# Two-layer transformer kernel on one core: a 128x4 high part of the block maximum, and the end of the first expert tiles in another order

## The chip, the core and the metric

One NeuronCore of a Trainium2 chip runs the whole program. The time is the device time of one execution in microseconds; less is better. The engines are TensorE (PE, with its weight loads as PEld), VectorE (DVE), ScalarE (ACT), GpSimd (POOL) and SyncE (SP, which issues DMAs).

## What is computed

Two layers over x of 2 x 1024 tokens of width 128. Each adds an attention-like part and a mixture of 8 experts to x:

```python
x = L0_attn_token_embeddings
xn = _layernorm(x, axis=-1)
x = x + _L0_attn_ref(xn, ...) + _L0_ffn_ref(xn, ...)
xn = _layernorm(x, axis=-1)
x = x + _L1_attn_ref(xn, ...) + _L1_ffn_ref(xn, ...)
```

The first layer's expert part sends each token to the expert with the largest gate (`h = gelu(xf @ w1)`, `y = h @ w2`). The second layer's attention takes, for each token and head, a softmax over 16 x 16 pairs of earlier tokens:

```python
A = jnp.einsum('bshd,bsjhd,bskhd->bshjk', Q, K_win, Kp_win) / jnp.sqrt(jnp.float32(D))
...
P = jax.nn.softmax(A.reshape(b, s, H, W1 * W2), axis=-1).reshape(b, s, H, W1, W2)
Z = jnp.einsum('bshjk,bsjhd,bskhd->bshd', P, V_win, Vp_win)
out = Z.reshape(b, s, OUT_DIM) @ Wo.T + x
```

## The kernel before

Each engine has its own instruction stream, written out by hand; they meet only through semaphores. Two stages matter here.

**The first expert tiles ("m0").** Tokens are sorted by expert into 24 tiles of 128 (`MTILES`). For tile n, PE transposes the tile (L1516), DVE copies it out of PSUM with an affine (`transposed`, L2075), PE makes the hidden products (L1522), ACT applies the gelu (L1058), PE makes the results (L1532), DVE copies them (`results`, L2072), and POOL sends them to memory with an indirect DMA (`send`, L680). In DVE's step i the order is `transposed(i+1)`, `results(i-1)`, then a function `beside_m0(i)` that hangs other work there. In steps 0 to 15 it adds the other parts of the layer to x; from step `RESULTS_AT` it adds the expert results. Those come back from memory in four quarters (semaphores `results_in0` to `results_in3`). SP issues the loads of quarters 0 and 1 once the first 15 tiles are stored, and those of 2 and 3 once all 24 are. `add_results(c)` adds quarter c (L2090, 128x512) and takes its statistics (L2092, four BN_STATS); `stats1(0)` (L2099 to L2104, six small operations) makes the variances of batch 0 from them. POOL raises them to the power -1/2 (L693 to L695, between two of its sends, at `n == MTILES - 3`), and with that DVE (`norms1(0)`, L2128) and ACT (L1108) write half each of the normalized rows of batch 0. PE turns these (L1569) and goes on to the projections of the second layer. Batch 1 follows in the same way, with `add_results(2)`, `add_results(3)` and `stats1(1)` on DVE; SP loads the second layer's expert weights behind the results.

**The second layer's attention.** 128 blocks (`BLOCKS`) of 16 tokens of one batch each. For block n PE runs masks (L1636) and scores (L1648) into one of three pairs of PSUM banks, then the shift of block n-2 (L1669), the turned maxima of block n-1 (L1661) and the value products of block n-3 (L1685). DVE runs `key_max(n)` (L2181: maxima over 1024 scores a row), `max_parts(n-1)` (L2192, L2196, L2197) and `times_values(n-3)` (L2210). ACT runs the exponential (L1153), spreads keys (L1145) and copies sums (L1162); POOL makes the products of queries and keys (L812), spreads values (L820) and adds up sums (L830 to L835). After every 16 blocks DVE also runs `quotients` (L2218 RECIPROCAL, L2219). `max_parts` makes nM, the negative maximum of 32 columns for each of 4 key groups (128x4, in PSUM), spreads it over 128 columns, and writes two bf16 parts that sum to it: `hi_of_low` is the rounded value on some rows and zero on the others (a factor `low_part` for each row), `mparts` is the rest.

Of the kernel before, what the change touches and what calls it, by code (L numbers as in the profile page):

```python
# [34 lines left out]
P = 128  # L35
# [16 lines left out]
HG = 4  # L52
# [37 lines left out]
RESULTS_AT = 19  # L90
# [93 lines left out]
def build(nc, ctx, a, out):  # L184
# [155 lines left out]
    hi_of_low = sb("block_max_hi_of_low_rows", [P, 2, HG, WIN], BF16)  # L340
# [278 lines left out]
    def _(pool):  # L619
# [35 lines left out]
        def send_results(tag):  # L655
# [32 lines left out]
            for n in range(FIRST_TILE[tag], FIRST_TILE[tag] + MTILES):  # L688
                send(n // XR, n % XR)
                if n == MTILES - 3:  # L690
                    L = lnb[:, 0]
                    pool.wait_ge(sem("ln_var"), B + 2)
                    chain(pool.tensor_scalar(L[:, 3], L[:, 3], 1.0 / D, LN_EPS, ALU.mult, ALU.add), st)  # L693
                    chain(pool.tensor_tensor(L[:, 6], L[:, 3], minus_half[:, 0:MT], ALU.pow), st)
                    pool.tensor_tensor(L[:, 1], L[:, 0], L[:, 6], ALU.mult).then_inc(sem("ln_scale"), 1)  # L695
                if n == FIRST_TILE["m1"] + LOOP_FROM["m1"] - 2:
                    pool.wait_ge(sem("ln_var"), B + 2 + B)
                    chain(pool.tensor_scalar(col[:, 3, :], col[:, 3, :], 1.0 / D, LN_EPS, ALU.mult, ALU.add), st)
                    pool.tensor_tensor(col[:, 3, :], col[:, 3, :], minus_half[:], ALU.pow).then_inc(sem("ln_scale"), 1)
# [494 lines left out]
    def _(pe):  # L1194
# [400 lines left out]
        for k in range(VPB):  # L1595
            values_and_gate(k)
        setup_product("Wkp", 0)
# [123 lines left out]
    def _(dve):  # L1721
# [363 lines left out]
        def add_results(c):  # L2085
# [4 lines left out]
            chain(dve.tensor_tensor(x_tok[:, v, :], x_tok[:, v, :], tmp_tok[:, v, :], ALU.add), st)  # L2090
            for t in range(4 * c, 4 * c + 4):
# [15 lines left out]
        def beside_m0(i):  # L2107
# [3 lines left out]
            elif RESULTS_AT <= i < RESULTS_AT + QH:  # L2111
                add_results(i - RESULTS_AT)
                if i == RESULTS_AT + QH - 1:
                    stats1(0)

        tile_copies(TileCopies(dve, "m0", times_one, ln2_affine), FIRST_TILE["m0"], 0, "m0", beside=beside_m0)

        def norms1(b):
# [11 lines left out]
            last.then_inc(sem("xn1_ready"), 1)  # L2130

# [17 lines left out]
        norms1(0)  # L2149
        take_logits(0)  # L2150
        add_results(2)
        add_results(3)
# [32 lines left out]
        def max_parts(n):  # L2185
# [10 lines left out]
            chain(dve.tensor_scalar(hi_of_low[:, two], spread_nM, low_part[:], None, ALU.mult), st)  # L2196
            dve.tensor_tensor(mparts[:, two], spread_nM, hi_of_low[:, two], ALU.subtract) \  # L2197
# [118 lines left out]
```

## Time and profile before

| | |
|---|---|
| time, median of 3 runs | 988.48 us (986.4 to 992.54) |
| the profiled execution | 990.46 us, of which span 988.7 us |
| PE busy | 899.5 us (91%) |
| DVE busy | 809.3 us (82%) |
| ACT busy | 616.8 us (62%) |
| POOL busy | 454.8 us (46%) |
| mean granted TensorE clock | 0.946 |

The span runs from the first to the last instruction. Busy shares are means over stages with different limits: the m0 stage ends near 514 us, and the block loop of the second attention runs from about 549 to 907 us. A row of the timeline has its start, its duration, the engine, the line and the operation; idle time ahead of it and what ended that stand in brackets.

### The profile page before, as it was taken

Reading aid. Unit: us, or ns where it says so; the run is one execution under the profiler, and the core shown is the slowest. Engines: PE = TensorE matmul, PEld = TensorE weight load, DVE = VectorE, ACT = ScalarE, POOL = GpSimd, SP = SyncE. Lnnn points to the kernel's source line nnn. Section 1 sums busy time; section 2 is a strip of 40 time slices with the busy share of each in tenths; the row PEclk is TensorE's granted clock in tenths of the full one; section 3 lists DMA queues with packets and bytes.
Section 4 is the critical chain, followed back from the end, with each engine's and each line's share of the span. In section 5 each row is a group of like instructions: output and inputs, shape, how many; then the busy total and the mean of one; then the engine's idle time right before and its main releaser. Section 6 shows DMA issues by size and latency. Waiting matters only on the chain.

```text
span 988.7 us, 21855 instructions
## 1 busy us (share of the span) xinstructions
PE 899.5 (91%) x7985; PEld 451.9 (46%) x7985; DVE 809.3 (82%) x1733; ACT 616.8 (62%) x936; POOL 454.8 (46%) x722
## 2 busy tenths in 40 slices
PE   4879999999999999987987899999999999997983
PEld 2312222222222223477974455555555555553973
DVE  6588999999999997474735888899899998996576
ACT  7656777777777777631355566565666656564941
POOL 3033000100001002343541499997878778786594
PEclk9578999999999999976998999999999999998997
DMA  3334821020212000152227111100000000001113
GB/s 89 100 90 115 144 80 53 23 73 6 70 33 75 2 2 3 38 162 55 65 77 221 34 36 35 36 29 27 25 26 27 24 27 24 27 19 34 39 41 104
DMA packets 71148, 54.12 MB, mean 55 GB/s; under 512 B 8931, under 2 KB 65235, under 8 KB 71043
## 3 DMA queue, kind: packets, MB, share of 16 engines
q1 hardware_dynamic: 67971, 47.25, 17.7%
q0 software_dynamic: 3072, 5.48, 1.8%
q8 instruction: 65, 1.06, 0.4%
q14 instruction: 40, 0.33, 0.1%
HBM read 38.73 MB, written 13.69 MB: 53 GB/s over the span
## 4 chain that ended last, share of the span: by engine, by line
PE 67%; DVE 11%; POOL 10%; issue 6%; ACT 3%; DMA 1%; POOLq 1%; SPq 1%; DVEq 0%; ACTq 0%
PE ps L1320 13%; PE ps L1303 11%; PE ps L1685 9%; PE ps L1270 8%; PE ps L1648 8%; PE ps L1661 3%; PE ps L1636 3%; DVE mx_halves L1846 2%; PE ps L1669 2%; PE ps L1522 2%; PE ps L1532 2%; POOL arena L830 1%; DVE z_and_den L2218 1%; POOL arena L812 1%; DVE key_max L2181 1%
## 5 line engine op out<-in xcount | busy, mean ns | idle before, releaser
L1846 DVE TENSOR_REDUCE mx_halves<-ps 128x1 f32<-128x512 f32 x512 | 328.6, 686 | 24.1 <-PE ps L1270 20.7
L1027 ACT ACTIVATE arena<-ps 128x1024 f32<-128x1024 f32 x256 | 248.1, 1021 | 96.0 <-PE ps L1303 96.0
L2181 DVE TENSOR_REDUCE key_max<-ps 128x64 f32<-128x1024 f32 x128 | 156.5, 1224 | 26.1 <-PE ps L1648 18.6
L1320 PE MATMUL ps<-arena 128*32 128x512 f32 x1024 | 137.2, 608 | 0.0
L1153 ACT ACTIVATE arena<-ps 128x1024 f32<-128x1024 f32 x128 | 131.1, 1024 | 9.7 <-PE ps L1669 7.8
L1303 PE MATMUL ps<-arena 123*128 123x512 bf16 x512 | 135.3, 387 | 0.1
L1648 PE MATMUL ps<-arena 64*128 64x256 f32 x1024 | 132.0, 377 | 1.1 <-POOL arena L812 1.0
L1162 ACT ACTIVATE xnT_and_red<-ps 128x256 f32<-128x256 f32 x128 | 49.2, 384 | 130.5 <-DVE xnT_and_red L2210 130.5
L731 POOL CAST max_parts<-neg_max 128x16 bf16<-128x16 f32 x16 | 3.1, 193 | 268.5 <-DVE neg_max L1835 268.5
L1270 PE MATMUL ps<-arena 48*128 48x512 bf16 x512 | 103.0, 403 | 12.8 <-DVE mx_halves L1846 10.8
L1648 PEld LDWEIGHTS ps<-arena 64*128 64x128 f32 x1024 | 97.7, 187 | 10.2 <-ACT arena L1145 2.4
L1270 PEld LDWEIGHTS ps<-arena 48*128 48x128 bf16 x512 | 24.6, 93 | 168.6 <-DVE mx_halves L1846 154.7
L830 POOL TENSOR_TENSOR arena<-xnT_and_red 128x512 f32<-128x512 f32 x64 | 81.3, 1270 | 6.8 <-ACT xnT_and_red L1162 6.8
L1685 PE MATMUL ps<-arena 128*32 128x256 f32 x1024 | 81.1, 387 | 2.3 <-ACT xnT_and_red L1162 1.8
L1685 PE MATMUL ps<-arena,quad_rows 128*32 128x256 f32 x1024 | 81.4, 383 | 0.0
L812 POOL TENSOR_TENSOR arena<-arena 128x512 f32<-128x512 f32 x64 | 69.3, 1083 | 9.1 <-DVE arena L2136 9.1
L820 POOL TENSOR_TENSOR arena<-arena,quad_rows 128x256 f32<-128x256 f32 x64 | 46.7, 729 | 51.6 <-PE ps L1685 46.6
L680 POOL DMA_INDIRECT m_results<-arena x48 | 50.3, 1047 | 39.8 <-DVE arena L2072 34.2
L1303 PEld LDWEIGHTS ps<-arena 123*128 123x128 bf16 x512 | 40.5, 99 | 61.3 <-ACT arena L1027 23.0
L1145 ACT ACTIVATE arena<-arena,head_columns 128x256 f32<-128x256 f32 x128 | 63.0, 499 | 0.1
L1522 PE MATMUL ps<-arena 128*128 128x128 f32 x384 | 55.6, 290 | 5.4 <-DVE arena L2072 4.5
L1669 PE MATMUL ps<-spread_max,block_max_parts 64*128 64x512 bf16 x256 | 49.0, 378 | 11.4 <-DVE block_max_parts L2197 11.4
(322 smaller groups left out, 1323.9 us busy)
## 6 DMA issues: line engine op xcount, KB each, us to landing
arena<-v_padded SPq DMA_DIRECT2D x128, 64.0 KB
arena<-in_L_ffn_w SPq DMA_DIRECT2D x2, 2048.0 KB, 9.0
arena<-in_L_ffn_w SPq DMA_DIRECT2D x16, 256.0 KB, 6.7
m_tokens_sorted<-xnT_and_red SPq DMA_DIRECT2D x2, 1548.0 KB, 16.2
arena<-m_tokens_sorted SPq DMA_DIRECT2D x48, 64.5 KB, 1.9
arena<-q_parts SPq DMA_DIRECT2D x32, 96.0 KB
arena<-q_parts SPq DMA_DIRECT2D x80, 32.0 KB
arena<-k_parts SPq DMA_DIRECT2D x24, 96.0 KB
```

Of the source, the lines that this page charges most:

```text
L812: pool.tensor_tensor(qk[:, p % PRING], q.unsqueeze(3).broadcast_to([P, B, TB, W]), kw, ALU.mult) \
L830: chain(pool.tensor_tensor(sum8, of[:, :, 0:8], of[:, :, 8:16], ALU.add), st)
L1027: act.activation(probs[:, k % 2, 2 * pair:2 * pair + 2, :], ps[:, 2 * pair:2 * pair + 2, :], ACT.Exp, scale=SCALE) \
L1153: act.activation(wprobs[:, n % 2].rearrange("p g s j -> p (g s j)"), ps[:, 2 * (n % SRING):2 * (n % SRING) + 2, :].rearrange("p a n -> p ( ...
L1270: pe.matmul(ps[:, ring_bank(r + half), :], Qs[side, slot, (qh * HG + h) * CH + q * P:(qh * HG + h) * CH + (q + 1) * P], keys[side, slot, a ...
L1303: mm = pe.matmul(ps[:, SC + h, :], Ks[0:SK, slot, h * T + m * P:h * T + (m + 1) * P], Qs[0:SK, slot, (qh * HG + h) * CH:(qh * HG + h + 1) ...
L1320: mm = pe.matmul(ps[32 * h:32 * h + 32, YB, :], Vg[:, G % RING, m, h, :], probs[:, n % 2, h, :], start=m == 0, stop=m == MT - 1)
L1522: m = pe.matmul(ps[:, 1 + u % ER, f * P:(f + 1) * P], wcur[:, u % ER, f * P:(f + 1) * P], xsT[:, u % ER, :], start=True, stop=True)
L1648: mm = pe.matmul(ps[:, 2 * (n % SRING) + x, g2 * TB * W:(g2 + 1) * TB * W], kdiag[side, c % 2, i, g2 * HG * WIN:(g2 + 1) * HG * WIN], qk[s ...
L1685: mm = pe.matmul(ps[32 * g:32 * g + 32, SUMS, part * TB * W:(part + 1) * TB * W], lhs, wprobs[:, n % 2, g].rearrange("p s j -> p (s j)"), ...
L1846: dve.tensor_reduce(mxh[:, X % 2, i % 2, i // 2:i // 2 + 1], ps[:, ring_bank(r), :], AX, ALU.max, negate=True).then_inc(sem("ring_taken"), 1)
L2181: dve.tensor_reduce(cmax[:, n % 2].rearrange("p (g s) -> p g s", s=TB), ps[:, t:t + 2, :].rearrange("p a (g s j) -> p (a g) s j", s=TB, j= ...
```

## The change

`hi_of_low` becomes 128x4 a block instead of 128x128: DVE's multiplication (L2196) reads and writes 4 columns, and the subtraction (L2197) reads the result spread over 32 columns for each of the 4, as it already reads nM.

The statistics leave `add_results` for a function `results_stats` of their own. In the m0 tiles, step 18 adds quarter 0, step 19 takes its statistics, step 20 adds quarter 1, step 21 takes its statistics and runs `stats1(0)`, and step 22 runs `norms1(0)`; before, step 19 did quarter 0, step 20 quarter 1 and `stats1(0)`, and `norms1(0)` stood behind the last tile. POOL's power stands behind the send of tile 20 and not of tile 21. PE waits for the copy of tile 23 ahead of the first key projection, since the projection's PSUM bank held a result.

```diff
-RESULTS_AT = 19
+RESULTS_AT = 18
...
-    hi_of_low = sb("block_max_hi_of_low_rows", [P, 2, HG, WIN], BF16)
+    hi_of_low = sb("block_max_hi_of_low_rows", [P, 2, HG], BF16)
...
-                if n == MTILES - 3:
+                if n == MTILES - 4:
...
             values_and_gate(k)
+        pe.wait_ge(sem("tile_ys_ready"), FIRST_TILE["m0"] + MTILES)
         setup_product("Wkp", 0)
...
             chain(dve.tensor_tensor(x_tok[:, v, :], x_tok[:, v, :], tmp_tok[:, v, :], ALU.add), st)
+
+        def results_stats(c):
+
             for t in range(4 * c, 4 * c + 4):
                 last = dve.bn_stats(stats[:, t, :], x_tok[:, t, :])
             chain(last, st)
...
-            elif RESULTS_AT <= i < RESULTS_AT + QH:
-                add_results(i - RESULTS_AT)
-                if i == RESULTS_AT + QH - 1:
+            elif RESULTS_AT <= i < RESULTS_AT + 2 * QH:
+                c, by = divmod(i - RESULTS_AT, 2)
+                if by == 0:
+                    add_results(c)
+                else:
+                    results_stats(c)
+                if i == RESULTS_AT + 2 * QH - 1:
                     stats1(0)
-
-        tile_copies(TileCopies(dve, "m0", times_one, ln2_affine), FIRST_TILE["m0"], 0, "m0", beside=beside_m0)
+            elif i == RESULTS_AT + 2 * QH:
+                norms1(0)
...
-        norms1(0)
         take_logits(0)
-        add_results(2)
-        add_results(3)
+        for c in range(QH, NCH):
+            add_results(c)
+            results_stats(c)
         stats1(1)
...
-            chain(dve.tensor_scalar(hi_of_low[:, two], spread_nM, low_part[:], None, ALU.mult), st)
-            dve.tensor_tensor(mparts[:, two], spread_nM, hi_of_low[:, two], ALU.subtract) \
+            chain(dve.tensor_scalar(hi_of_low[:, two], nM, low_part[:], None, ALU.mult), st)
+            dve.tensor_tensor(mparts[:, two], spread_nM,
+                              hi_of_low[:, two].unsqueeze(2).broadcast_to([P, HG, WIN]), ALU.subtract) \
                 .then_inc(sem("win_mparts"), 1)
```

VectorE's order from the copy of tile 18 to the end of the m0 tiles, before. L2075 takes a turned tile, L2072 a result, L2090 and L2092 are an addition and its statistics, L2128 is `norms1(0)`, `arena` holds the tiles:

```order
357 L2072 TENSOR_SCALAR arena<-ps 128x128
358 L2090 TENSOR_TENSOR x_tok<-x_tok,tmp_tok 128x512
359 L2092 BN_STATS stats<-x_tok 128x6 x4
360 L2075 TENSOR_SCALAR arena<-ps,col_L_ffn_ln_w,col_L_ffn_ln_b 128x128
361 L2072 TENSOR_SCALAR arena<-ps 128x128
362 L2090 TENSOR_TENSOR x_tok<-x_tok,tmp_tok 128x512
363 L2092 BN_STATS stats<-x_tok 128x6 x4
364 L2099 TENSOR_TENSOR first_norm_columns<-stats 128x8
```

and the end of that stretch before:

```order
370 L2075 TENSOR_SCALAR arena<-ps,col_L_ffn_ln_w,col_L_ffn_ln_b 128x128
371 L2072 TENSOR_SCALAR arena<-ps 128x128
372 L2075 TENSOR_SCALAR arena<-ps,col_L_ffn_ln_w,col_L_ffn_ln_b 128x128
373 L2072 TENSOR_SCALAR arena<-ps 128x128 x3
374 L2128 TENSOR_SCALAR xn_tok<-x_tok,first_norm_columns 128x128 x4
```

The same engine after the change (its lines are numbered a little higher: L2076, L2073, L2091, L2096, L2136), from the copy of tile 17:

```order
355 L2073 TENSOR_SCALAR arena<-ps 128x128
356 L2091 TENSOR_TENSOR x_tok<-x_tok,tmp_tok 128x512
357 L2076 TENSOR_SCALAR arena<-ps,col_L_ffn_ln_w,col_L_ffn_ln_b 128x128
358 L2073 TENSOR_SCALAR arena<-ps 128x128
359 L2096 BN_STATS stats<-x_tok 128x6 x4
360 L2076 TENSOR_SCALAR arena<-ps,col_L_ffn_ln_w,col_L_ffn_ln_b 128x128
361 L2073 TENSOR_SCALAR arena<-ps 128x128
362 L2091 TENSOR_TENSOR x_tok<-x_tok,tmp_tok 128x512
363 L2076 TENSOR_SCALAR arena<-ps,col_L_ffn_ln_w,col_L_ffn_ln_b 128x128
364 L2073 TENSOR_SCALAR arena<-ps 128x128
365 L2096 BN_STATS stats<-x_tok 128x6 x4
366 L2103 TENSOR_TENSOR first_norm_columns<-stats 128x8
```

and its end after the change:

```order
371 L2108 SCALAR_TENSOR_TENSOR first_norm_columns<-first_norm_columns 128x8
372 L2076 TENSOR_SCALAR arena<-ps,col_L_ffn_ln_w,col_L_ffn_ln_b 128x128
373 L2073 TENSOR_SCALAR arena<-ps 128x128
374 L2136 TENSOR_SCALAR xn_tok<-x_tok,first_norm_columns 128x128 x4
375 L2073 TENSOR_SCALAR arena<-ps 128x128 x2
```

An addition and its statistics now have a tile's two copies between them, the six small operations stand behind the copy of tile 20 instead of tile 19, and the four normalizations stand ahead of the copies of tiles 22 and 23 instead of behind them.

GpSimd's order around the power, the change's difference (L680 is the send of one tile, L693 to L695 are the power's three operations):

```order
-L680 DMA m_results<-arena 5120x128 x22
+L680 DMA m_results<-arena 5120x128 x21
 L693 TENSOR_SCALAR first_norm_columns<-first_norm_columns 128x8
 L694 TENSOR_TENSOR first_norm_columns<-first_norm_columns,minus_half 128x8
 L695 TENSOR_TENSOR first_norm_columns<-first_norm_columns 128x8
-L680 DMA m_results<-arena 5120x128 x2
+L680 DMA m_results<-arena 5120x128 x3
```

One send, that of tile 21, has moved from ahead of the power to behind it.

## Rows read from the trace of the kernel before

**Rows 1.** The page's chain that ended last: shares of the span by engine

```profile
PE 67%; DVE 11%; POOL 10%; issue 6%; ACT 3%; DMA 1%; POOLq 1%; SPq 1%; DVEq 0%; ACTq 0%
```

**Rows 2.** Waits, 549 to 907 us: engine line <- releaser: us in total, times, longest

```profile
PEld ps L1669 <- DVE block_max_parts L2197: 15.5, 9, 3.1
...
DVE key_max L2181 <- PE ps L1648: 18.6, 61, 0.9
```

**Rows 3.** Timeline around one DVE stall of the block loop: start us, us, engine line op

```profile
763.46 1.23 DVE L2181 TENSOR_REDUCE key_max<-ps 128x64 f32<-128x1024 f32 x1
...
765.85 1.74 DVE L2218 RECIPROCAL z_and_den<-z_and_den 128x256 f32<-128x256 f32 x1
...
768.02 1.21 DVE L2181 TENSOR_REDUCE key_max<-ps 128x64 f32<-128x1024 f32 x1
...
770.40 1.21 DVE L2181 TENSOR_REDUCE key_max<-ps 128x64 f32<-128x1024 f32 x1
...
773.35 1.23 DVE L2181 TENSOR_REDUCE key_max<-ps 128x64 f32<-128x1024 f32 x1 [0.49 <-PE ps L1648]
...
784.03 1.23 DVE L2181 TENSOR_REDUCE key_max<-ps 128x64 f32<-128x1024 f32 x1 [0.25 <-PE ps L1648]
```

**Rows 4.** Timeline, first expert tiles' end (idle before and releaser in brackets)

```profile
494.58 1.43 SPq L420 DMA_DIRECT2D tmp_tok<-m_results  x2
...
499.89 0.68 DVE L2090 TENSOR_TENSOR x_tok<-x_tok,tmp_tok 128x512 f32<-128x512 f32 x1
...
502.07 0.30 PE L1516 MATMUL ps<-ident,arena 128*128 128x128 f32 x1 [0.40 <-DVE arena L2075]
...
502.75 0.87 DVE L2092 BATCH_NORM_STATS2 stats<-x_tok 128x6 f32<-128x128 f32 x4
...
503.16 1.06 PE L1532 MATMUL ps<-arena 128*128 128x128 f32 x8
...
504.31 0.17 DVE L2104 SCALAR_TENSOR_TENSOR first_norm_columns<-first_norm_columns 128x8 f32<-128x8 f32 x1
...
507.13 0.29 DVE L2072 TENSOR_SCALAR arena<-ps 128x128 f32<-128x128 f32 x1 [1.43 <-PE ps L1532]
...
507.69 0.97 POOL L680 DMA_INDIRECT m_results<-arena  x1 [1.46 <-DVE arena L2072]
...
508.70 0.21 POOL L693 TENSOR_SCALAR first_norm_columns<-first_norm_columns 128x8 f32<-128x8 f32 x1
...
510.98 1.22 DVE L2128 TENSOR_SCALAR xn_tok<-x_tok,first_norm_columns 128x128 f32<-128x128 f32 x4 [0.57 <-POOL first_norm_columns L695]
...
512.48 0.98 POOL L680 DMA_INDIRECT m_results<-arena  x1 [0.30 <-issue]
...
514.84 0.36 SPq L420 DMA_DIRECT2D tmp_tok<-m_results  x1
...
518.59 0.68 DVE L2090 TENSOR_TENSOR x_tok<-x_tok,tmp_tok 128x512 f32<-128x512 f32 x1
```

**Rows 5.** Loads of the last two results quarters (tile tmp_tok, 514 to 516 us)

```profile
DMA to landing us min/median/max: 2.6/2.9/3.1
```

**Rows 6.** DVE groups: line op, tiles, shapes xcount, busy us, mean ns, idle before

```profile
L2181 DVE TENSOR_REDUCE key_max<-ps 128x64 f32<-128x1024 f32 x128 | 156.5, 1224 | 26.1 <-PE ps L1648 18.6
...
L2196 DVE TENSOR_SCALAR block_max_hi_of_low_rows<-ps,low_part_rows 128x128 bf16<-128x128 f32 x128 | 44.9, 351 | 4.5
...
L2197 DVE TENSOR_TENSOR block_max_parts<-ps,block_max_hi_of_low_rows 128x128 bf16<-128x128 f32 x128 | 37.3, 292 | 4.4
```

**Rows 7.** DVE groups of other places, same columns as the last

```profile
L1753 DVE TENSOR_SCALAR tmp_tok<-tile_start,ps 128x16 int32<-128x16 f32 x1 | 0.2, 239 | 0.0
...
L1984 DVE TENSOR_SCALAR tiles_past_first_run<-count_from,run_ends 128x24 f32<-128x24 f32 x1 | 0.3, 340 | 0.0
...
L1915 DVE TENSOR_TENSOR chosen<-route,columns 128x128 bf16<-128x128 f32 x1 | 0.7, 682 | 0.0
```

**Rows 8.** Busy us (instructions) of PE, PEld, DVE, ACT, POOL, then PEclk, DMA, GB/s

```profile
520.00:530.00 10.00, 6.29 (x23) 4.34 (x22) 4.99 (x20) 5.84 (x12) 0.58 (x4) 0.72 1.06 332
```

More of the change, by code:

```diff
@@ L2130, in norms1 @@
             last.then_inc(sem("xn1_ready"), 1)
+        tile_copies(TileCopies(dve, "m0", times_one, ln2_affine), FIRST_TILE["m0"], 0, "m0", beside=beside_m0)
         def setup_dve(name, c):
```

## The prediction

> **What bounds the kernel now.** I read the page's chain that ended last first, since shares of busy time mix stages. PE holds 67% of it, DVE 11%, POOL 10% [rows 1]. The change touches two places, so each is read by itself.
>
> In the block loop of the second attention I read the waits in both directions. DVE's `key_max` waited 61 times for PE's scores, 18.6 us in all; PE's shift waited only 9 times for DVE's `block_max_parts`, but 15.5 us in all [rows 2]. So most blocks are PE's, and DVE is late a few times by much. The timeline shows when. `key_max` starts are 4 blocks apart at 773.35 and 784.03, both behind a wait for PE: 10.68 / 4 = 2.67 us a block, PE's pace [rows 3]. Where DVE does not wait, from 768.02 to 770.40, it needs 2.38 us [rows 3]. DVE thus has 2.67 - 2.38 = 0.29 us to spare in a block, and idles it away ahead of `key_max` (26.1 us / 128 = 0.20 a block, [rows 6]). Once in 16 blocks `quotients` stands in between: from its start at 765.85 to the next `key_max` at 768.02 are 2.17 us. From 763.46 to 773.35 are three blocks in 9.89 us, against 3 x 2.67 = 8.01: a stall of 1.88 us [rows 3]. The code has 8 quotients, the last behind the loop, so 7 such stalls.
>
> At the end of the first expert tiles the timeline gives a serial chain. Statistics from 502.75 and the six small operations to 504.31 + 0.17 = 504.48 are on DVE; then POOL, which had first to send tile 21 (507.69, 0.97 us), starts the power at 508.70; DVE's normalization starts at 510.98 [rows 4]. So the variances lie ready for 4.2 us, while POOL waits for a tile and sends it. All of the second layer waits for these rows.
>
> **The change, part by part.**
>
> *The power ahead of the send of tile 21.* What is new first is when the variances are there. PE's results of tile 20 run from 503.16 for 1.06 us; the transposition ahead of them had waited 0.40 us for DVE, which was busy with the first addition and its statistics [rows 4]. With addition and statistics in different steps that wait goes, so they end at 503.16 + 1.06 - 0.40 = 503.82. DVE's copy takes 0.29 us at most (the copy at 507.13); say it gives way after 0.2. Then come four statistics and the six operations, by before's rows 504.48 - 502.75 = 1.73 us: variances at about 505.8, so 1.3 us later than before. POOL has sent tile 20 by then (copy to send 507.69 - 507.13 = 0.56, send 0.97: 503.85 + 0.56 + 0.97 = 505.4). The power and its way to DVE took 510.98 - 508.70 = 2.28: `norms1(0)` starts at 505.84 + 2.28 = 508.1 and not 510.98, 2.9 us earlier. PE's own last results would end about 509.3 by the same shift, and its turning of the rows starts behind DVE's four normalizations (1.22 us) at 509.4, so PE does not hold them up.
>
> *What is queued behind them.* DVE's copies of tiles 22 and 23 stand behind the wait for the power, and POOL's sends of 21 to 23 with them; SP's loads of results quarters 2 and 3 wait for those sends, and SP's expert weights behind the loads. The copies come at 508.1 + 1.2 = 509.3 and 509.6; tile 22 is sent at 509.3 + 0.56 = 509.9, tile 23 some 1.2 us later, at 511.1, against 512.48 [rows 4]. The load follows 514.84 - 512.48 = 2.36 behind it, at 513.5, and lands 2.6 us later [rows 4, 5]: 516.1. DVE's addition of quarter 2, before at 518.59, would be due at 518.59 - 2.9 = 515.7. So the load is late next, and takes back 0.4 to 0.5: from here on the chain is **2.4 us** earlier. Two additions of a tile's size go with one answer: the addition of quarter 0 one step earlier finds its data (issued 494.58, at most 3.1 us to land: 497.7, against 499.89 less a step of some 1.8 to 2 us), and costs a few tenths that PE's products cover; if that cover were gone it would cost those tenths once. PE's new wait for tile 23's copy is over at about 509.9, long ahead of the key projection: nothing.
>
> *The 128x4 multiplication.* Before it took 351 ns for 128x128 [rows 6]. Its nearest rows: a TENSOR_SCALAR with a PSUM source and a scalar from memory, 128x16, took 239 ns; a 128x24 one with a scalar from memory took 340 ns [rows 7]. The first is nearer in source and size; the 112 columns between 128 and 16 take 112 ns there, so 4 columns make 227. I take 0.13 us saved, with 0.01 and 0.18 as ends. The subtraction (292 ns) keeps its size; I take it unchanged. In an ordinary block the 0.13 only lengthens DVE's wait for PE, worth nothing. In a stall it counts twice: one multiplication stands ahead of `quotients`, the next between the late `key_max` and the shift that PE waits for. So 7 x 2 x 0.13 = **1.8 us**; ends 7 x 2 x 0.01 = 0.1 and 7 x 2 x 0.18 = 2.5.
>
> *The sum.* 2.4 + 1.8 = 4.2 us. Against the profiled execution's own 990.46 that gives 986.3; against the median of the runs, 988.48, which is 2.0 us less, **984.3 us**.
>
> **A row that could speak against the subtraction.** One DVE operation on 128x128 with a spread operand and a bf16 result took 682 ns and not 292: `chosen`, L1915 [rows 7]. If the subtraction, whose second operand is now spread too, took that, it would cost 0.39 more in each block. The Trainium skill, page "SBUF — State Buffer", section "SBUF: two separate sides", says that DVE with two SBUF operands and GpSimd lock each other out of a shared port for a whole instruction. `chosen` has two such operands, the subtraction has one in PSUM. By that rule the sum stays 984.3; without it, the next rival's 989.7.
>
> **The rivals.**
>
> *The subtraction grows to 0.68 us (other side: slower).* DVE's own period becomes 2.38 - 0.13 + 0.39 = 2.64, still just under 2.67, but each stall grows by 2 x (0.39 - 0.13) = 0.52: 7 x 0.52 = 3.6, less 2.4: 1.2 us slower, 989.7. It decides from a growth where 14 x (growth - 0.13) exceeds 2.4, so 0.30 more (0.59 us); above 0.71 us every block is DVE's and each further 0.1 costs 13 us. For it: the one 682 ns row. Against: nM is already a spread operand of both operations at 351 and 292.
>
> *The m0 part brings nothing downstream.* If the loads of quarters 2 and 3 start no earlier than 514.84 (sends held by the normalizations), DVE's addition stays at 518.59 and only 1.8 is left: 986.7. Against: all four links above come out earlier.
>
> *DVE is the bound in every block.* Then 128 x 0.13 = 16.6, plus 2.4: 969.5. For it: DVE is busy nearly all of the loop. Against: the 61 waits and the 0.29 to spare.
>
> *The clock falls elsewhere.* From 520 to 530 us the granted clock was 0.72, so part of it at the lower of the two levels (1.2 GHz) [rows 8], where PE was busy only 6.29 of 10 us. Moving PE's gaps by 2 us can add such a stretch or take one out: 10 x 0.28 = 2.8 us either way at most, 981.5 or 987.1.
>
> **How the numbers follow.** Chances: the forecast 0.70 (its own range, by the ends of the multiplication and 1.1 to 2.9 for the m0 part, 983.1 to 987.3), m0 part lost 0.10, clock 0.12, larger subtraction 0.05, DVE the bound 0.03. The three runs of before spread over 6 us, so a median may lie 1.5 off by itself. The range 980.0 to 989.8 takes in all but DVE the bound and the tails of the others. About 1% (9.9 us) is what a measurement of this kernel can tell from no change. Faster by more needs DVE to be the bound, or two gains at once: 0.05. Slower by more needs a subtraction above about 0.8 us or a wait that I do not see: 0.04. Within 1%: 0.91.
>
> **What would show it.** Right: the multiplication near 0.23 us and the subtraction at 0.29; `key_max` starts still 2.67 apart, DVE's total wait ahead of them grown by some 128 x 0.13 = 17 us, and the 7 stalls near 1.6 instead of 1.88; DVE's normalization about 2.9 us earlier, the addition of quarter 2 about 2.4 earlier and released by a DMA, and the block loop starting 2.4 earlier. Wrong: a block pace other than 2.67; a subtraction above 0.3; the addition of quarter 2 at 518; a clock below full in the block loop.

## The result and the profile after

| | before | after |
|---|---|---|
| median of 6 runs | 986.57 us | 979.16 us (976.39 to 981.89) |
| the profiled execution | 990.46 us, span 988.7 | 981.89 us, span 980.0 |
| DVE busy | 809.3 us | 792.8 us |
| PE busy | 899.5 us | 887.8 us |
| mean granted TensorE clock | 0.946 | 0.953 |

The ratio of after to before is 0.9907, 95% interval 0.9888 to 0.9926. The change gives 0.74 to 1.12%, some 9 us (0.0093 x 988; the interval is 7.3 to 11.1), where 4.2 us were forecast. The two medians of the table alone are 7.4 us apart, the low end of that. The time, 979.16, lies just below the range. Its size sits on the border between "within 1%" and "faster by over 1%".

First the operations that the change touches. The page of after, its costliest groups (line engine op, out<-in, shapes, count | busy, mean ns | idle before, releaser):

```profile
L2191 DVE TENSOR_REDUCE key_max<-ps 128x64 f32<-128x1024 f32 x128 | 156.5, 1223 | 36.8 <-PE ps L1649 36.8
...
L1162 ACT ACTIVATE xnT_and_red<-ps 128x256 f32<-128x256 f32 x128 | 49.1, 383 | 112.6 <-DVE xnT_and_red L2221 112.6
```

The timeline of after (start us, us, engine, line, operation), the two operations of one block:

```profile
766.41 0.22 DVE L2206 TENSOR_SCALAR block_max_hi_of_low_rows<-ps,low_part_rows 128x4 bf16<-128x4 f32 x1
766.66 0.29 DVE L2207 TENSOR_TENSOR block_max_parts<-ps,block_max_hi_of_low_rows 128x128 bf16<-128x128 f32 x1
```

The multiplication fell from 351 ns [rows 6] to 0.22, and the subtraction kept its 0.29. Both are as forecast. What the 0.13 us bought is not. The waits of after from 549 to 907 us (waiting <- waited for: us in total, times, longest):

```profile
ACT xnT_and_red L1162 <- DVE xnT_and_red L2221: 112.6, 128, 2.9
...
PEld ps L1637 <- ACT arena L1153: 52.2, 125, 1.1
...
DVE key_max L2191 <- PE ps L1649: 36.8, 112, 1.0
PEld ps L1670 <- DVE block_max_parts L2207: 14.1, 9, 2.9
```

DVE's `key_max` now waits for PE in 112 blocks; before it did in 61 [rows 2]. In the same list ScalarE's `take_sums` (L1162) waited 125.5 us for DVE before, and 112.6 after. That row was there before the change, and the prediction did not read it.

Where the time went shows in the starts of the exponentials, one a block. The timeline of before:

```profile
755.70 1.02 ACT L1153 ACTIVATE arena<-ps 128x1024 f32<-128x1024 f32 x1
...
758.32 1.02 ACT L1153 ACTIVATE arena<-ps 128x1024 f32<-128x1024 f32 x1
...
761.05 1.02 ACT L1153 ACTIVATE arena<-ps 128x1024 f32<-128x1024 f32 x1
...
763.67 1.02 ACT L1153 ACTIVATE arena<-ps 128x1024 f32<-128x1024 f32 x1
...
766.39 1.03 ACT L1153 ACTIVATE arena<-ps 128x1024 f32<-128x1024 f32 x1
...
770.79 1.02 ACT L1153 ACTIVATE arena<-ps 128x1024 f32<-128x1024 f32 x1
```

and of after:

```profile
755.82 1.02 ACT L1153 ACTIVATE arena<-ps 128x1024 f32<-128x1024 f32 x1
...
758.44 1.02 ACT L1153 ACTIVATE arena<-ps 128x1024 f32<-128x1024 f32 x1
...
761.06 1.02 ACT L1153 ACTIVATE arena<-ps 128x1024 f32<-128x1024 f32 x1
...
765.35 1.02 ACT L1153 ACTIVATE arena<-ps 128x1024 f32<-128x1024 f32 x1
```

Before, the blocks alternate: 2.62, 2.73, 2.62, 2.72, and then the stall of 4.40. After, every ordinary block takes 2.62 and the stall takes 4.29. The loop has 127 intervals. 51 blocks of 2.72 became 2.62 (5.2 us); the seven stalls shortened by 0.95 us together; the ten blocks around the twenty-fourth, half of which take 3.2 us, with the scores waiting 0.3 us for POOL's products (L812), became 0.7 longer together; and the last interval went from 3.05 to 2.11 (0.9). With rounding that is 6.4 us between the first exponential and the last. The last interval is not the change's: in a second execution of the changed kernel (below) it is 3.05 again, and the loop is 5.45 us shorter than before. The first exponential stands at 553.26 before and at 550.71 after, 2.55 us earlier; that alone proves little, since in the run with the multiplication alone, whose m0 part is the old one, it stood 2.3 earlier too. What runs ahead of it drifts by that much; a common mark is used for it further down.

The 2.62 us that are left are not TensorE's work alone. PE's masks (L1637 in after) write the PSUM pair of three blocks earlier, so they wait for ScalarE's exponential of that block, 125 times in the list above and as often before. One turn of it in the timeline of after:

```profile
756.92 0.10 PEld L1637 LDWEIGHTS ps<-mask_toks,mask_keys 64*128 64x128 bf16 x2 [0.41 <-ACT arena L1153]
```

The exponential ends at 755.82 + 1.02 = 756.84, the masks start 0.08 later, scores and shift follow in PE's order, and behind the shift the next exponential starts at 758.44: 2.62. This is a loop of PE and ScalarE that closes within one block. In after the masks follow the exponential by 0.08 or 0.09 in nearly every ordinary block; before they did so in every second one and came 0.19 behind it in the others, the ones of 2.72. No run here changes this loop, so that it sets the 2.62 is read from the trace and not tested.

The end of the first expert tiles in the timeline of after, to be laid beside [rows 4]:

```profile
495.77 0.97 SPq L420 DMA_DIRECT2D tmp_tok<-m_results  x2
...
498.65 0.69 DVE L2091 TENSOR_TENSOR x_tok<-x_tok,tmp_tok 128x512 f32<-128x512 f32 x1 [0.17 <-DMA tmp_tok<-m_results]
...
506.24 0.19 POOL L693 TENSOR_SCALAR first_norm_columns<-first_norm_columns 128x8 f32<-128x8 f32 x1 [0.48 <-DVE first_norm_columns L2108]
...
508.51 1.22 DVE L2136 TENSOR_SCALAR xn_tok<-x_tok,first_norm_columns 128x128 f32<-128x128 f32 x4 [1.85 <-POOL first_norm_columns L695]
...
511.43 0.97 POOL L680 DMA_INDIRECT m_results<-arena  x1 [0.30 <-issue]
...
513.78 0.91 SPq L420 DMA_DIRECT2D tmp_tok<-m_results  x2
...
516.78 0.69 DVE L2091 TENSOR_TENSOR x_tok<-x_tok,tmp_tok 128x512 f32<-128x512 f32 x1 [2.23 <-DMA tmp_tok<-m_results]
```

What runs ahead of this stretch differs by some us between two executions, so times are taken from a common mark, POOL's send just ahead of the load of results. The timeline of before has it first, that of after second:

```profile
494.19 0.97 POOL L680 DMA_INDIRECT m_results<-arena  x1 [1.00 <-DVE arena L2072]
```

```profile
494.76 0.96 POOL L680 DMA_INDIRECT m_results<-arena  x1 [0.99 <-DVE arena L2073]
```

This execution ran 0.57 us later at that point, by a part that the change doesn't touch. With that the normalization came 510.98 - 508.51 + 0.57 = 3.0 us earlier (forecast 2.9), and the addition of quarter 2 came 518.59 - 516.78 + 0.57 = 2.4 earlier (forecast 2.4), released by a DMA, as forecast.

### The profile page after: what moved, and what is told of

Read it like the earlier page. It is cut to its first block, busy times and chain, and to the rows that moved or that the text cites. A ratio compares the mean times of both kernels' runs of the same rounds, so it can differ in the third digit from the quotient of the medians.

```text
span 980.0 us, 21858 instructions
## 1 busy us (share of the span) xinstructions
PE 887.8 (91%) x7985; PEld 450.1 (46%) x7985; DVE 792.8 (81%) x1733; ACT 619.9 (63%) x936; POOL 456.1 (47%) x722
## 4 chain that ended last, share of the span: by engine, by line
PE 67%; DVE 11%; POOL 10%; issue 6%; ACT 2%; DMA 2%; POOLq 1%; SPq 1%; DVEq 0%; ACTq 0%
PE ps L1320 13%; PE ps L1303 11%; PE ps L1270 8%; PE ps L1686 8%; PE ps L1649 8%; PE ps L1662 3%; PE ps L1637 3%; DVE mx_halves L1847 2%; PE ps L1522 2%; PE ps L1670 2%; PE ps L1532 2%; POOL arena L830 2%; DVE z_and_den L2229 1%; POOL arena L812 1%; DVE key_max L2191 1%
## 5 line engine op out<-in xcount | busy, mean ns | idle before, releaser
L2191 DVE TENSOR_REDUCE key_max<-ps 128x64 f32<-128x1024 f32 x128 | 156.5, 1223 | 36.8 <-PE ps L1649 36.8
L1162 ACT ACTIVATE xnT_and_red<-ps 128x256 f32<-128x256 f32 x128 | 49.1, 383 | 112.6 <-DVE xnT_and_red L2221 112.6
L1686 PE MATMUL ps<-arena 128*32 128x256 f32 x1024 | 78.9, 380 | 2.4 <-ACT xnT_and_red L1162 1.8
L1686 PE MATMUL ps<-arena,quad_rows 128*32 128x256 f32 x1024 | 78.9, 379 | 0.0
L812 POOL TENSOR_TENSOR arena<-arena 128x512 f32<-128x512 f32 x64 | 69.2, 1082 | 9.1 <-DVE arena L2146 9.1
L680 POOL DMA_INDIRECT m_results<-arena x48 | 51.6, 1075 | 38.4 <-DVE arena L2073 32.8
```

What stands on the lines that cost most here:

```text
L812: pool.tensor_tensor(qk[:, p % PRING], q.unsqueeze(3).broadcast_to([P, B, TB, W]), kw, ALU.mult) \
L1686: mm = pe.matmul(ps[32 * g:32 * g + 32, SUMS, part * TB * W:(part + 1) * TB * W], lhs, wprobs[:, n % 2, g].rearrange("p s j -> p (s j)"), ...
L2191: dve.tensor_reduce(cmax[:, n % 2].rearrange("p (g s) -> p g s", s=TB), ps[:, t:t + 2, :].rearrange("p a (g s j) -> p (a g) s j", s=TB, j= ...
```

## The experiments

Two theories. **A, a loop over two blocks.** The multiplication lay on a closed chain through three engines (VectorE, ScalarE, TensorE) whose own length, 5.34 us for two blocks, was above the 2 x 2.62 = 5.24 of the loop above, so that all ran at the chain's pace. **B, the forecast's picture**: ordinary blocks are PE's and only stalls gain; the other 5 us come from somewhere else, for instance from the moved m0 steps and the clock.

The chain of A in the trace of before, one turn of it:

```profile
751.70 1.03 PE L1648 MATMUL ps<-arena 64*128 64x256 f32 x8
...
752.77 1.22 DVE L2181 TENSOR_REDUCE key_max<-ps 128x64 f32<-128x1024 f32 x1
...
754.62 0.29 DVE L2197 TENSOR_TENSOR block_max_parts<-ps,block_max_hi_of_low_rows 128x128 bf16<-128x128 f32 x1
...
754.83 0.41 DVE L2210 TENSOR_TENSOR xnT_and_red<-ps,arena 128x256 f32<-128x256 f32 x1
...
755.28 0.39 ACT L1162 ACTIVATE xnT_and_red<-ps 128x256 f32<-128x256 f32 x1 [0.88 <-DVE xnT_and_red L2210]
...
755.78 0.19 PEld L1685 LDWEIGHTS ps<-arena 128*32 128x32 f32 x8
...
757.04 1.03 PE L1648 MATMUL ps<-arena 64*128 64x256 f32 x8
...
758.12 1.23 DVE L2181 TENSOR_REDUCE key_max<-ps 128x64 f32<-128x1024 f32 x1
```

Scores of block n let `key_max(n)` start. In DVE's order `max_parts(n-1)` and `times_values(n-3)` stand behind it. `take_sums(n-3)` on ScalarE waits for `times_values`; both read one PSUM bank, and when `take_sums` is done the bank is free. PE's `value_products(n-2)` writes that bank, so it waits (its weight load starts 0.11 after the copy's end, 755.67). Behind it in PE's order stand the scores of block n+2. The turn takes 758.12 - 752.77 = 5.35 us. Of this 2.51 lie between `key_max` and the copy, and one multiplication is among them. No engine is busy all along this chain; each waits a little for the next. Less 0.13 the chain is 5.21, and 5.24 is longer, so the loop of PE and the exponential takes over with 0.03 to spare: the most that can be won is 0.10 to 0.11 a pair of blocks.

**The multiplication alone**, on the kernel before:

```diff
-    hi_of_low = sb("block_max_hi_of_low_rows", [P, 2, HG, WIN], BF16)
+    hi_of_low = sb("block_max_hi_of_low_rows", [P, 2, HG], BF16)
...
-            chain(dve.tensor_scalar(hi_of_low[:, two], spread_nM, low_part[:], None, ALU.mult), st)
-            dve.tensor_tensor(mparts[:, two], spread_nM, hi_of_low[:, two], ALU.subtract) \
+            chain(dve.tensor_scalar(hi_of_low[:, two], nM, low_part[:], None, ALU.mult), st)
+            dve.tensor_tensor(mparts[:, two], spread_nM,
+                              hi_of_low[:, two].unsqueeze(2).broadcast_to([P, HG, WIN]), ALU.subtract) \
```

> The kernel before with the 128x4 multiplication alone. Theory A (the multiplication lies on a loop over two blocks: scores, key maxima, parts of the maximum, times_values, ScalarE's copy of the sums, value products, scores): the blocks at 2.72 us fall to 2.62, some 51 x 0.10 = 5.1 us, and 7 stalls shrink by 0.1 to 0.15: about 6 us in all, ratio near 0.994. Theory B (as predicted: only the 7 stalls, 2 x 0.13 each, the rest of the result from the first expert tiles or from the clock): 1.8 us, ratio 0.998, blocks alternate at 2.62 and 2.72 as before.

Ratio 0.9926, interval 0.9902 to 0.9951: 7.3 us (4.8 to 9.7) from the multiplication alone, where the forecast gave it 1.8. The ordinary blocks take 2.62 (one takes 2.79) and the stalls 4.28. The loop of its profiled execution is 354.31 - 348.49 = 5.8 us shorter than before. That is A.

**The moved m0 steps alone**: the changed kernel with the multiplication as it was (the diff above the other way round).

> The changed kernel with the 128x128 multiplication of before put back: only the end of the first expert tiles is changed. By the prediction's sum 2.4 us faster than before (ratio 0.9975); by the two traces 3 us at the first block, some of it by the clock. If theory A on the multiplication holds, this run and the one with the multiplication alone add up to the change's 9; if not, this run must show 7 us.

Ratio 0.9980 (0.9965 to 0.9995): 2.0 us (0.5 to 3.5), where 2.4 were forecast. The blocks alternate between 2.62 and 2.72 as before and the stalls take 4.40. The two parts add up, 7.3 + 2.0 = 9.3 against the change's 9.2, though each has an interval of 1.5 us or more to either side. The traces bear the m0 part out: taken from POOL's mark of above, the first exponential starts at 59.07 before and at 58.93 with the multiplication alone, and at 55.95, 57.06 and 56.17 in after, in its repeat and in this run, so 1.9 to 3.1 us earlier wherever the m0 part is the new one.

**The changed kernel once more**, without an edit, on the same chip as the next two:

> The changed kernel unaltered, beside these three on one chip, as their base: ratio to the kernel before near 0.991.

0.9909 (0.9877 to 0.9941), 980.06 us: the gain repeats. Its blocks and stalls are those of after, but the last interval of the loop is 3.05 and not 2.11. The windows around the last blocks, after first and the repeat second (columns as in [rows 8]):

```profile
897.00:899.00 2.00, 1.28 (x22) 0.52 (x18) 0.94 (x3) 1.19 (x3) 0.25 (x1) 1.00 0.03 8
```

```profile
894.00:896.00 2.00, 1.91 (x22) 0.95 (x26) 0.95 (x5) 1.37 (x2) 0.00 (x0) 0.50 0.01 4
```

In both PE had waited 2.4 us for `block_max_parts` in the seventh stall; then the granted clock stayed at 1.00 in one execution and was 0.50 in the other, where eight value products took 1.08 us and not 0.64. One kernel shows both, so no difference of 0.9 us in this place is put down to an edit below.

**One more operation on the chain, and beside it.** The changed kernel with one BN_STATS of 128x128 in each block, whose result nothing reads: once between `max_parts` and `times_values`, where it lies on the chain, and once behind `times_values`, where it does not. DVE's work grows equally.

```diff
+    extra = sb("extra", [P, BLOCKS, 6])
...
                 .then_inc(sem("win_mparts"), 1)
+            dve.bn_stats(extra[:, n], rows["L1_attn_beta"][:])
```

> The changed kernel with one more VectorE operation in each block, a BN_STATS of 128x128 (some 0.28 us, 0.2 from start to start) into a tile that nobody reads, between the parts of the maximum and times_values. VectorE's own need is then 2.25 + 0.2 = 2.45 us, under PE's 2.62. Theory A: the loop over two blocks grows from 5.21 to 5.41, 2.70 a block instead of 2.62: 8 to 9 us over 102 ordinary blocks, and 1 to 3 us in the stalls; about 10 us slower than the changed kernel. Theory B (VectorE's idle time takes it): only the stalls, 1 to 3 us slower.

> The same additional operation, behind times_values and ahead of the next key maxima, so not on the way to the sums. Theory A: the ordinary blocks stay at 2.62, since VectorE waits for PE there; only the 7 stalls grow, by 0.2 to 0.4 each: 1.4 to 2.8 us slower than the changed kernel. A third theory, C (VectorE is simply too full, wherever the work stands): as slow as the one with the operation ahead of times_values, about 10 us.

On the chain: ratio 1.0014 (0.9994 to 1.0034), 10.6 us slower than the changed kernel by the ratios, as A has it. Behind it: 0.9959 (0.9943 to 0.9976), 5.1 slower, half of what the theory of a VectorE that is simply too full asks for, and more than A's 1.4 to 2.8. The timeline with the operation on the chain:

```profile
755.99 0.28 DVE L2211 BATCH_NORM_STATS2 extra<-row_L_attn_beta 128x6 f32<-128x128 f32 x1
756.19 0.41 DVE L2223 TENSOR_TENSOR xnT_and_red<-ps,arena 128x256 f32<-128x256 f32 x1
...
756.91 1.02 ACT L1154 ACTIVATE arena<-ps 128x1024 f32<-128x1024 f32 x1
...
759.67 1.02 ACT L1154 ACTIVATE arena<-ps 128x1024 f32<-128x1024 f32 x1
...
762.32 1.02 ACT L1154 ACTIVATE arena<-ps 128x1024 f32<-128x1024 f32 x1
```

The next operation starts 0.20 us after the start of the added one, so the chain is 5.21 + 0.20 = 5.41 long, and the two blocks take 762.32 - 756.91 = 5.41. Behind `times_values` the ordinary blocks stay at 2.62, though DVE does the same work. What is lost there lies elsewhere: the stalls take 4.40 and not 4.29 and one of them 4.93 (1.3 us together), and about one pair in 16 blocks takes 0.2 more (1.3 together): 2.6 in the profiled execution. The other 2.5 us of the 5.1 stay unexplained; both ratios are uncertain by 0.2%.

**Two moves of the m0 part undone, one at a time**, on the changed kernel: `norms1(0)` back behind the last tile's copy, and the power back behind the send of tile 21.

```diff
-            elif i == RESULTS_AT + 2 * QH:
-                norms1(0)
...
+        norms1(0)
         take_logits(0)
```

> The changed kernel with the four normalizations back behind the copies of tiles 22 and 23. The power is ready at 508.5 in the changed kernel's profile, PE's last results at 509.5, so VectorE's normalizations would start some 1.4 us later (509.9), but the sends of tiles 22 and 23 and the loads behind them some 0.3 to 0.5 earlier, and these loads end the wait at the third addition: within 0.5 us of the changed kernel. If the loads do not matter, 1.4 us slower.

```diff
-                if n == MTILES - 4:
+                if n == MTILES - 3:
```

> The changed kernel with GpSimd's power back behind the send of tile 21. The send of tile 21 starts about 506.9 and holds the power until 508, so the normalizations start 1.7 us later; the sends of 22 and 23 and the loads are later by about 1.2. Expected 1.2 to 1.7 us slower than the changed kernel. If the gain came from elsewhere (PE's two waits), no difference.

The place of the norms is worth nothing that can be measured: 0.9898 (0.9873 to 0.9924), the change's own ratio. With the power later the kernel is 4.1 us slower: 0.9948 (0.9928 to 0.9967). Taken from POOL's mark its normalization is 1.75 us later than in after (15.50 against 13.75) and the addition of quarter 2 1.74 later (23.76 against 22.02), which is what was expected. The first exponential is 2.0 later than in after and 0.9 later than in its repeat. With both ratios uncertain by 0.2% the 4.1 us can be as little as 1.4, so the 1.2 to 1.7 expected are at the low end of what was measured; the m0 part as a whole measured 2.0 us. What this step is worth by itself stays open.

**What is left: the stalls.** The seven stalls of about 4.29 stand against a block of 2.62, 1.67 us each, 11.7 in all, since `quotients` (L2229 and L2230 in after) holds DVE. If A holds, work behind `times_values` should be nearly free in small pieces. So the rounds were taken apart: 64 pieces of 32 columns, the reciprocal in the odd blocks' steps and the product in the even ones', both behind `times_values`.

```diff
+        def pair_quotients(p, by):
...
+            if by == 0:
+                dve.wait_ge(sem("win_z"), p + 1)
+                dve.reciprocal(den, den).then_inc(sem("zT_ready"), 1)
+            else:
+                dve.wait_ge(sem("zT_ready"), 2 * p + 1)
+                dve.tensor_tensor(z, z, den, ALU.mult).then_inc(sem("zT_ready"), 1)
...
-        QLAG = 14
+        QLAG = 15
...
-            if n >= QLAG + CHUNK and (n - QLAG) % CHUNK == 0:
-                quotients((n - QLAG) // CHUNK - 1)
+            if QLAG <= n < QLAG + BLOCKS:
+                pair_quotients(*divmod(n - QLAG, B))
```

> The changed kernel with the quotients in 64 pieces of 32 columns (a reciprocal in one block, a multiplication in the next) instead of 8 of 256 columns. Each piece takes some 0.25 to 0.3 us behind times_values, where VectorE has 2.62 - 2.25 = 0.37 us to spare. Theory A and the prediction's reading of the stalls both say: the 7 stalls of 1.6 to 1.9 us go (about 12 us), ordinary blocks stay at 2.62, and the last quotients end 1.5 us earlier: 11 to 13 us faster than the changed kernel, ratio to before near 0.979. If a piece costs more than the spare time (a reciprocal of 256 columns takes 1743 ns, so 32 may take 0.28 or, with a larger fixed part, 0.4), the blocks slow down and the gain shrinks.

A miss: 0.9982 (0.9965 to 0.9998), 7.4 us slower than the changed kernel. The timeline of this kernel says why:

```profile
784.79 0.34 DVE L2230 RECIPROCAL z_and_den<-z_and_den 128x32 f32<-128x32 f32 x1
...
787.33 1.26 POOL L830 TENSOR_TENSOR arena<-xnT_and_red 128x512 f32<-128x512 f32 x1
...
787.41 1.23 DVE L2233 TENSOR_TENSOR z_and_den<-z_and_den 128x32 f32<-128x32 f32 x1
...
788.57 1.21 DVE L2191 TENSOR_REDUCE key_max<-ps 128x64 f32<-128x1024 f32 x1
```

The stalls are gone and the reciprocals cost nothing. The product, though, takes 0.18 us in 28 of its 64 places and over 1 us in 24. A long one ends 0.05 after POOL's addition (787.41 + 1.23 = 788.64; 787.33 + 1.26 = 788.59). It reads two tiles from SBUF, and POOL reads SBUF too; the reciprocal, with one operand, takes 0.34 also in the 62 of its 64 places where POOL works beside it. An operand in PSUM makes the same difference: in after POOL works beside `times_values` in 118 of 128 blocks, and it takes 0.41 or 0.42 in all of them. The Trainium skill, page "SBUF — State Buffer", section "SBUF: two separate sides", says that such an operation of VectorE and one of GpSimd that reads SBUF exclude each other for a whole instruction. The trace agrees.

Two kernels put this to use. In the first the reciprocal stays in pieces behind `times_values`, and the product is whole again, 128x256 once in 16 blocks, but between `key_max` and `max_parts` of an even block, where POOL is idle:

```diff
+        def pair_reciprocal(p):
...
+            dve.wait_ge(sem("win_z"), p + 1)
+            dve.reciprocal(den, den).then_inc(sem("zT_ready"), 1)
...
-            chain(dve.reciprocal(den, den), st)
+            dve.wait_ge(sem("zT_ready"), (c + 1) * CHUNK // B + c)
...
+            if n > QLAG + 1 and (n - QLAG) % CHUNK == 0:
+                quotients((n - QLAG) // CHUNK - 1)
             if 1 <= n <= BLOCKS:
                 max_parts(n - 1)
...
+            if QLAG < n < QLAG + BLOCKS and (n - QLAG) % B:
+                pair_reciprocal((n - QLAG) // B)
```

> The changed kernel, with its eight rounds of quotients taken apart in another way than by pieces of 32 columns. The reciprocal runs in 64 pieces of 128x32, one in every odd block behind times_values (342 ns for one, in the run with the quotients by pair, where the blocks kept 2.62 us). The product with it stays whole, 128x256, once in 16 blocks, but stands between key_max and max_parts of an even block, where GpSimd has nothing to do for about 1.3 us. Theory A (the loop over two blocks through DVE's maxima, times_values, ScalarE's copy and PE's value products; the products of the last try were long only because GpSimd held the port): the reciprocals cost nothing, the product takes 0.4 to 0.6 us and costs 0.4 to 0.6 once in 16 blocks, in place of a stall of 1.67 us (4.29 less 2.62). Seven times 1.1 to 1.3 and the last round's 1.7 behind the loop: 9 to 11 us faster than the changed kernel, about 970 us, ratio to the kernel before 0.980. Theory B (a long product is no matter of GpSimd but of two SBUF operands in themselves): the product takes about 1.2 us and more wherever it stands, the gain is 4 us at most. If the reciprocals should hold up the loop, every second block would be longer by up to 0.3 us: slower than the changed kernel by up to 19 us.

In the second the 64 small products of the kernel above move to that same place:

```diff
+            if QLAG <= n < QLAG + BLOCKS and (n - QLAG) % B:
+                pair_quotients(*divmod(n - QLAG, B))
             if 1 <= n <= BLOCKS:
                 max_parts(n - 1)
...
-            if QLAG <= n < QLAG + BLOCKS:
+            if QLAG <= n < QLAG + BLOCKS and (n - QLAG) % B == 0:
```

> The changed kernel with quotients by pair of blocks, as in the run where they cost 8 us, but the 128x32 products stand ahead of max_parts in the even blocks, where GpSimd is idle, and not behind times_values. Theory of the port (DVE's product with two SBUF operands waits for a GpSimd instruction under way): all products take about 0.18 us, none 1.2; the loop over two blocks grows from 5.24 to about 5.21 + 0.18 = 5.39 less what is spare, so 2.65 to 2.70 us a block in the stretch with quotients, and there are no stalls: 4 to 9 us faster than the changed kernel, ratio to the kernel before 0.982 to 0.987. If the product's length has another cause, half of the products stay at 1.2 us wherever they stand, they now lie in the loop itself, and the kernel is over 20 us slower than the changed one.

The first: 0.9835 (0.9811 to 0.9860), 972.60 us median, **7.1 us faster than the changed kernel** (9 to 11 expected). The second: 0.9853 (0.9827 to 0.9880), 5.3 faster (4 to 9 expected). In the timeline of the second, a product and POOL's next operation:

```profile
656.82 0.18 DVE L2233 TENSOR_TENSOR z_and_den<-z_and_den 128x32 f32<-128x32 f32 x1
656.92 0.29 DVE L2202 TENSOR_REDUCE ps<-ps 128x4 f32<-128x128 f32 x1
657.18 0.73 POOL L820 TENSOR_TENSOR arena<-arena,quad_rows 128x256 f32<-128x256 f32 x1 [0.94 <-PE ps L1686]
```

Of the 64 products 48 now take 0.18 or 0.19, and in most of the loop their pair of blocks takes 2.62 + 2.69 = 5.31. The operation behind the product starts 0.10 after the product's start (656.92 - 656.82), so the chain is 5.21 + 0.10 = 5.31 long, as A has it. The other 16 take 0.22 to 1.02, which was not expected: nine of them about 0.7, from 593 to 640 us, where POOL runs late and is at work beside them, and they end 0.04 or 0.05 after its operation. With the same operation in the same number and only its place changed, the kernel is 12.7 us faster. In the timeline of the first, one whole product where POOL is idle and one where it is not:

```profile
754.89 0.42 DVE L2235 TENSOR_TENSOR z_and_den<-z_and_den 128x256 f32<-128x256 f32 x1
...
755.25 0.73 POOL L820 TENSOR_TENSOR arena<-arena,quad_rows 128x256 f32<-128x256 f32 x1 [0.59 <-PE ps L1686]
```

```profile
625.81 1.26 POOL L830 TENSOR_TENSOR arena<-xnT_and_red 128x512 f32<-128x512 f32 x1
626.38 0.98 DVE L2235 TENSOR_TENSOR z_and_den<-z_and_den 128x256 f32<-128x256 f32 x1
```

Seven of the eight take 0.42; one, in the stretch where POOL runs late, 0.98. A round costs its pair of blocks about 0.3 us (2.79 + 2.76 against 5.24) and no longer 1.67 and a block of 2.76. The 2 us that are missing to the expectation lie in the blocks around the twenty-fourth, 0.75 us longer together, and in single blocks of 2.76 later on.

## Why the prediction was wrong

The direction and the parts were right, and the price of the largest was not.

- **The failed step**: "In an ordinary block the 0.13 only lengthens DVE's wait for PE, worth nothing." It was worth 0.10 us in 51 blocks, 5.2 us. The steps of the reading that led there: 10.68 / 4 = 2.67 was called "PE's pace". It was a mean of 2.62 and 2.72: 2.72 was the chain's block, and 2.62 is the pace of PE together with ScalarE's exponential. The two starts that it rests on were four blocks apart, so the alternation was averaged away. And DVE's 0.29 us to spare was taken to mean that DVE sets nothing. DVE did wait for PE in about every second block (61 times, [rows 2]), but PE waited for DVE too, by way of ScalarE's copy, and the views of PE's waits for DVE alone [rows 2] don't show a wait that passes through a third engine.
- **The rival "DVE is the bound in every block"** asked the right question but took the multiplication's whole 0.13 a block, 16.6 us. On a chain that closes over two blocks one multiplication counts once in two blocks, and only down to PE's own pace: 0.10 a pair. Against it stood "the 61 waits and the 0.29 to spare", which don't speak against a loop.
- **The stalls** were mis-sized the other way: 1.8 forecast, 0.95 measured. The first of the two multiplications counted, the one ahead of `quotients`, stands ahead of both exponentials that bound the stall; from one subtraction to the next there is one multiplication, so it is 7 x 0.13 = 0.9.
- **DVE's wait ahead of `key_max`** was to grow by 17 us. It grew by 36.8 - 26.1 = 10.7: the 16.6 less the 6.1 by which blocks and stalls got shorter. That difference alone told that the pace had changed.
- **The m0 part** held: 2.4 forecast, 2.0 (0.5 to 3.5) measured alone, with the normalization and the addition of quarter 2 where they were said to be, so the rival by which it brings nothing is out. The step inside it that puts `norms1(0)` ahead of the last copies is worth nothing that can be measured by itself.
- **Multiplication and subtraction** held: 0.22 and 0.29; the upper end of the saving, 0.18, had no row behind it. The subtraction did not become a second `chosen` [rows 7], and the mechanism named for that row shows in the row itself. The timeline of before, where `chosen` took 0.68 beside POOL, and of after, where the same operation on the same shape took 0.29 with POOL idle:

```profile
540.57 0.72 POOL L820 TENSOR_TENSOR arena<-arena,quad_rows 128x256 f32<-128x256 f32 x1 [4.37 <-DMA arena<-v_padded]
540.76 0.68 DVE L1915 TENSOR_TENSOR chosen<-route,columns 128x128 bf16<-128x128 f32 x1
```

```profile
538.95 0.29 DVE L1916 TENSOR_TENSOR chosen<-route,columns 128x128 bf16<-128x128 f32 x1
```

- **The clock** was rightly kept out of the sum and given a chance of its own. The last interval of the loop was 3.05 before and 2.11 in after, 3.05 in the repeat of the same changed kernel, 2.97 to 3.06 in four variants, 2.62 in one and 2.11 in four: 0.9 us that come and go between executions and are nothing that the change brought.

The sum with the right terms: 5.2 for the ordinary blocks, 0.95 for the stalls and 2.4 for m0, less 0.7 for the blocks around the twenty-fourth, is 7.9 us. The measured 9.2 has an interval of 7.3 to 11.1, so this sum explains it as far as the runs can tell; what the last 1.3 us are, if they are there, is not shown.

## What to carry to other kernels

An engine that idles in each turn of a loop can still set its pace, by a chain that closes over several turns and several engines. Look at single turns: if they alternate while the work doesn't, a chain over that many turns is at work, its length is the sum of the turns, and what a shorter operation wins is the chain's excess over the next bound, once per closure. The pace that is left can again be a loop of two engines, as the 2.62 here. Before work is called hidden in such a loop, ask on which side of the operation that the next engine waits for it stands: the same BN_STATS cost 10.6 us ahead of `times_values` and 5.1 behind it. And before a difference at one place of a trace is put down to an edit, look at the same place in a second execution of the same kernel.

## What the runs showed of the hardware

- VectorE's product with two SBUF operands and an operation of GpSimd that reads SBUF did not overlap here: a 128x32 one took 0.18 us alone and up to 1.27 beside GpSimd's 1.26, ending 0.05 after it. A 128x256 one took 0.42 and 0.98, and the comparison `chosen` 0.29 and 0.68. Operations with one SBUF operand did overlap with GpSimd's: a 128x32 reciprocal took 0.34 at all 64 places, and `times_values`, with its other operand in PSUM, 0.41 or 0.42 at all 128.
- Back to back on VectorE, the operation behind a BN_STATS of 0.28 us started 0.20 after the start of that, and the one behind a product of 0.18 us 0.10 after its start: on the chain these two cost less than they last, two blocks took 5.41 and 5.31 where the chain without them is 5.21.
- One kernel was granted different clocks in the same place: 1.00 and 0.50 in the last interval of the loop, after the same wait of PE, 2.4 us. The end of the first expert tiles differs too: from 510 to 520 us the clock was 0.83 before and 1.00 in after, and from 520 to 530 us 0.72 [rows 8] and 0.66. The windows of after (busy us and instructions of PE, PEld, DVE, ACT and POOL, then clock, DMA share, GB/s):

```profile
510.00:520.00 10.00, 7.36 (x34) 4.38 (x33) 3.47 (x13) 5.86 (x11) 1.95 (x2) 1.00 0.51 149
520.00:530.00 10.00, 5.87 (x25) 5.32 (x26) 3.25 (x15) 4.26 (x10) 0.58 (x4) 0.66 1.08 323
```

PE's sixteen 128x136 products at 511.68 in after took 2.1 us at the full clock. The addition of quarter 2 that follows is released by its load, so there PE's speed did not set the time.
